# Graph mixer rebuilt: token-major on TensorE, upper triangle with column sums, gate groups of two pairs

**Profile.** How to read it: one execution, slowest core, us unless ns; L and a number is a source line. 1 busy time by engine, 2 the same in 40 slices (tenths; PEclk the granted TensorE clock), 3 DMA queues, 4 the chain that set the end, 5 groups by cost and what they waited for, 6 DMA issues and landing times. The chain is left out here.

```text
span 654.0 us, 11454 instructions
## 1 busy us (share of the span) xinstructions
PE 571.8 (87%) x4173; PEld 316.7 (48%) x4173; DVE 392.7 (60%) x733; ACT 292.2 (45%) x568; POOL 212.8 (33%) x237
## 2 busy tenths in 40 slices
PE   6799999999799999717968958779999989899996
PEld 3377776566344444215646312555556636334442
DVE  6999999710275677515013376438467753757775
ACT  2745282122346444415973844234554431464441
POOL 6540000010000799601021173000069960006994
PEclk9899989999979999956988988898999999899999
DMA  3620000000005936020162290500684500049461
GB/s 45 161 52 1 1 0 2 0 1 1 1 1 108 211 80 129 1 33 14 27 181 47 51 210 23 142 0 2 131 174 92 127 4 1 2 93 211 94 130 32
DMA packets 52420, 42.71 MB, mean 65 GB/s; under 512 B 21585, under 2 KB 37969, under 8 KB 52369
## 3 DMA queue, kind: packets, MB, share of 16 engines
q1 hardware_dynamic: 51489, 41.24, 29.4%
q10 hardware_dynamic: 880, 0.79, 0.6%
HBM read 39.00 MB, written 0.98 MB: 61 GB/s over the span
## 5 line engine op out<-in xcount | busy, mean ns | idle before, releaser
L389 PE MATMUL ps<-xn,wu 64*64 64x512 f32 x1664 | 217.7, 612 | 0.9 <-ACT area L470 0.9
L655 DVE TENSOR_TENSOR area<-ps,area 128x512 f32<-128x512 f32 x192 | 123.6, 685 | 76.1 <-PE ps L389 73.0
L542 POOL TENSOR_TENSOR X<-X,area 128x512 f32<-128x512 f32 x69 | 88.1, 1276 | 219.0 <-DVE area L670 213.6
L470 ACT ACTIVATE area<-ps 128x512 f32<-128x512 f32 x192 | 104.2, 595 | 119.1 <-PE ps L389 118.9
L389 PEld LDWEIGHTS ps<-xn,wu 64*64 64x64 f32 x1664 | 89.1, 137 | 96.9 <-issue 48.0
L405 PE MATMUL ps<-area,wd 64*64 64x512 f32 x448 | 117.4, 601 | 12.3 <-DVE area L667 8.0
L414 PE MATMUL ps<-area,wd 64*64 64x512 f32 x448 | 117.5, 602 | 0.2
L1124 DVE SCALAR_TENSOR_TENSOR area<-area 128x256 f32<-128x256 f32 x236 | 104.5, 518 | 0.5
L769 PE MATMUL ps<-R 128*128 128x512 f32 x252 | 67.3, 429 | 1.5 <-ACT area L954 1.5
L405 PEld LDWEIGHTS ps<-area,wd 64*64 64x64 f32 x448 | 30.3, 133 | 63.5 <-issue 22.0
L769 PEld LDWEIGHTS ps<-R 128*128 128x128 f32 x252 | 48.8, 195 | 18.3 <-ACT area L954 1.6
(11 more groups left out here) (259 smaller groups left out, 603.4 us busy)
## 6 DMA issues: line engine op xcount, KB each, us to landing
R<-gates SPq DMA_DIRECT2D x56, 512.0 KB, 6.9
wu<-in_L_ffn_w SPq DMA_DIRECT2D x48, 128.0 KB, 2.8
wd<-in_L_ffn_w SPq DMA_DIRECT2D x12, 128.0 KB, 2.6
wu<-in_L_ffn_W SPq DMA_DIRECT2D x4, 128.0 KB, 2.9
out<-X SPq DMA_DIRECT2D x4, 128.0 KB, 2.4
area<-area SPq DMA_DIRECT2D x1, 508.0 KB
area<-area SPq DMA_DIRECT2D x1, 448.0 KB
gates<-gT SPq DMA_DIRECT2D x6, 64.0 KB, 1.6
```

Of the source, the lines that this page charges most:

```text
L389: mm = nc.tensor.matmul(ps[cols, bank, :], wu[rows, wb, e, k, cols], xn[rows, g * CH:(g + 1) * CH], start=True, stop=True, tile_position=( ...
L470: nc.scalar.activation(act_s[:, half, :], ps[:, h1_bank(l, p, half), :], ACT.Silu)\
L542: nc.gpsimd.tensor_tensor(X[:, g * CH:(g + 1) * CH], X[:, g * CH:(g + 1) * CH], tmp[:, q % TR, :], ALU.add)\
L655: nc.vector.tensor_tensor(hid[:, u % HR, :], ps[:, half, :], act_s[:, half, :], ALU.mult)\
```

**Starting point.**

- median of 3 runs: 655.47 us (655.22 to 656.23)
- the profiled execution's own time: 655.95 us
- its span in the profile: 654.0 us
- TensorE busy: 571.8 us, 87%
- VectorE busy: 392.7 us, 60%
- ScalarE busy: 292.2 us, 45%
- GpSimd busy: 212.8 us, 33%
- mean granted TensorE clock: 0.934

**Reference program.**

```python
# _L1_conv_ref (graph mixer); N = Bs * Hs * Ws = 2048, Cs = 64
X = x.reshape(Cs, N).T                       # token-major view of the same memory
dist = |db| + |dh| + |dw|                    # distance of two tokens on the (b, h, w) grid
A = (dist == 1) + eye(N)
nrm = maximum(sqrt(sum(X * X, axis=1)), 1e-8)
sim = X @ X.T / (nrm[:, None] * nrm[None, :])
m = (A + sim) * 0.5
d = exp(diagonal(m) - logsumexp(m, axis=1))
out = relu(X * d[:, None]).reshape(Bs, Cs, Hs, Ws)

# _L1_ffn_ref (8 experts, top 2): for each expert e, summed over e
h = gelu(xf @ W1[e] + b1[e], approximate=False)
acc = acc + cw[:, e, None] * (h @ W2[e] + b2[e])
```

**Change tried.** The graph mixer no longer moves its data by DMA between the two layouts. TensorE transposes the layer norm's result directly, strided copies put it in token order, and the result is turned back by matmuls that select every fourth row. The tokens are stored in another order, so the neighbour products use other shifts (with two more small adjacency matrices, Cdiag and Cshift), and their sources are contiguous. The cosines are plain fp32 products of 64 rows, with two pieces at a time on the two halves of the array, and only from the diagonal tile on; the exponentials go to SBUF, and VectorE adds each row of tiles into one accumulator whose columns TensorE sums. The gates are loaded in groups of two pairs, and in the GELU layer VectorE adds the first eight pairs to X. Warm-up matmuls of the mixer go from 24 to 10.

```diff
-GROUP = 4
+GROUP, WGROUP = 2, 4
+EGROUPS = EARLY // GROUP
...
-WARM0, WARM_GRAPH = 4, 24
+WARM0, WARM_GRAPH = 4, 10
...
+EB = 3
...
-            for k in order if l == GELU_LAYER else (2, 0, 3, 1, *order[4:]):
+            for k in order if l == GELU_LAYER else (4, 0, 5, 1, 6, 2, 7, 3, *order[8:]):
                 slot, e, g = gates_at(l, k)[0], k * GROUP % E, k * GROUP // E
-                if k >= 4:
-                    sp.wait_ge(S("y_weighed"), YBASE[l] + (k - 1) * GROUP - EARLY)
+                if k >= 2 * EGROUPS:
+                    sp.wait_ge(S("y_weighed"), YBASE[l] + (k - EGROUPS + 1) * GROUP - EARLY)
...
+            def add_early(q):
+                dve.wait_ge(S("y_scaled"), EARLY * l + q + 1)
+                if q:
+                    dve.wait_ge(S("added_gelu"), q)
+                nc.vector.tensor_tensor(X[:, 0:CH], X[:, 0:CH], ysb[:, q, :], ALU.add)\
+                    .then_inc(S("added_gelu") if q < EARLY - 1 else S("x_updated"), 1)
...
+                    if q:
+                        add_early(q - 1)
+                add_early(EARLY - 1)
...
         def graph_sync(sp):
-            z_load(sp, 0)
-            sp.wait_ge(S("zd_done"), 4)
+            sp.wait_ge(S("zn_done"), 2)
             sp.wait_ge(S("zeroed"), 1)
-            sp.dma_start(Zh[0:P - 1], Zd[1:P, :, 0, :]).then_inc(S("shifted"), 16)
-            sp.dma_start(Zb[0:P - IMG], Zd[IMG:P, :, 0, :]).then_inc(S("shifted"), 16)
+            last = P - IMG
+            for dst, src in ((Zh[0:last], Zn[1:last + 1]), (Zh[last:P - 1], Zn[last + 1:P])):
+                sp.dma_start(dst, src).then_inc(S("shifted_w"), 16)
+            for dst, src in ((Zb[0:last], Zn[IMG:P]), (Zb[last:P, 0::2], Zn[0:IMG, 1::2])):
+                sp.dma_start(dst, src).then_inc(S("shifted_h"), 16)
             ffn_load(sp, 2)
...
+        def cos_pieces(i):
+            pieces = 4 if i < NT // 2 else 2
+            return pieces, (NTOK - i * P) // pieces
+        def column_sum(pe, m):
+            pe.wait_ge(S("col_added"), m - 1)
+            nc.tensor.matmul(ps[:, 3, m:m + 1], colacc[:, m * P:(m + 1) * P], one, start=True, stop=True)\
+                .then_inc(S("col_summed"), 1)
         def graph_tensor(pe):
             ln_tensor(pe, 2)
-            pe.wait_ge(S("z_loaded"), 16 * B)
-            for i in range(NT):
-                mm = nc.tensor.transpose(ps[:, 4 + i // 8, (i % 8) * C:(i % 8 + 1) * C], Z[:, i::NT], ident[0:C, 0:C])
-                if i % 8 == 7:
+            for b in range(BLOCKS):
+                pe.wait_ge(S("ln_done"), 2 * 2 + b // 4 + 1)
+                mm = nc.tensor.transpose(ps[:, 6 + b // 4, b % 4 * P:(b % 4 + 1) * P], xn[:, b * P:(b + 1) * P], ident[:])
+                if b % 4 == 3:
                     mm.then_inc(S("zt_turned"), 1)
             for i in range(NT):
-                pe.wait_ge(S("zd_done"), 2 * (i // 8) + 2)
-                mm = nc.tensor.transpose(ps[:, i // 4, (i % 4) * P:(i % 4 + 1) * P],
-                                         Zd[:, i].rearrange("p a r -> p (a r)"), ident[:])
+                pe.wait_ge(S("zn_done"), i // 8 + 1)
+                for a in range(2):
+                    mm = nc.tensor.matmul(ps[64 * a:64 * a + 64, i // 4, (i % 4) * P:(i % 4 + 1) * P], Zn[:, i, :], ident[:],
+                                          start=True, stop=True, tile_position=(0, 64 * a))
                 if i % 4 == 3:
                     mm.then_inc(S("zn_turned"), 1)
+            pe.wait_ge(S("zn_copied_act"), 2)
+            pe.wait_ge(S("zn_copied_dve"), 2)
             for i in range(NT):
                 if i >= 2:
                     pe.wait_ge(S("exp_done"), i - 1)
...
+                pieces, n = cos_pieces(i)
+                for k in range(pieces):
+                    rows = slice(64 * (k % 2), 64 * (k % 2) + 64)
+                    mm = nc.tensor.matmul(ps[:, 4 * (i % 2) + k, 0:n], ZN[rows, i * P:(i + 1) * P],
+                                          ZN[rows, i * P + k * n:i * P + (k + 1) * n], start=True, stop=True,
+                                          tile_position=(64 * (k % 2), 0))
                 mm.then_inc(S("cos_done"), 1)
+                if i >= 9:
+                    for m in range(2 * i - 17, 2 * i - 15):
+                        column_sum(pe, m)
+            for m in range(15, NT):
+                column_sum(pe, m)
             pe.wait_ge(S("nbr_ready"), 1)
             pe.wait_ge(S("exp_done"), NT)
-            for n, (m, v) in enumerate(((Hadj, dots[:, 1, :]), (Badj, dots[:, 2, :]), (ident[:], nbr))):
-                mm = nc.tensor.matmul(ps[:, 0, 0:NT], m, v, start=(n == 0), stop=(n == 2))
+            out = ps[:, 0, 0:NT]
+            for n, (o, m, v) in enumerate(((out, Hadj, dots[:, 1, :]), (out, Badj, dots[:, 2, :]), (out, ident[:], nbr),
+                                           (out[:, 0::2], Cdiag, dots[:, 2, 0::2]), (out[:, 1::2], Cshift, dots[:, 2, 0::2]))):
+                mm = nc.tensor.matmul(o, m, v, start=(n == 0), stop=(n == 4))
             mm.then_inc(S("nbr_done"), 1)
-            keep_warm(WARM_GRAPH, 7)
+            keep_warm(WARM_GRAPH, 6)
+            tiles = yt.rearrange("p (a j s r) -> p a s j r", a=2, j=J, s=2)
+            for ch in range(NCH):
+                pe.wait_ge(S("graph_out"), ch + 1)
+                out = ps[:, 4 + ch, :].rearrange("p (j q r) -> p j q r", j=2, q=4)
+                for q in range(4):
+                    for c in range(4):
+                        mm = nc.tensor.matmul(out[32 * c:32 * c + 32, :, q, :], ident[:, q::4],
+                                              tiles[:, c // 2, c % 2, 2 * ch:2 * ch + 2, :], start=True, stop=True,
+                                              tile_position=(0, 32 * c))
+                mm.then_inc(S("graph_turned"), 1)
+        def zt_piece(j, h):
+            return Zt[:, h::2, :].rearrange("p l (a j m) -> p j a m l", a=2, j=J)[:, j]
+        def turned_piece(j, h):
+            return ps[:, 6 + j // 2, :].rearrange("p (j s a m l) -> p j s a m l", j=2, s=2, a=2, m=B)[:, j % 2, h]
         def graph_scalar(act):
             ln_scalar(act, 2)
...
+            act.wait_ge(S("zt_turned"), 1)
+            for j in range(2):
+                for h in range(2):
+                    nc.scalar.activation(zt_piece(j, h), turned_piece(j, h), ACT.Copy).then_inc(S("zt_copied"), 1)
+            act.wait_ge(S("zt_copied"), 8)
+            nc.scalar.activation(zsq, Zt, ACT.Square).then_inc(S("zt_done"), 1)
             act.wait_ge(S("ss_done"), 1)
             nc.scalar.activation(nrm, ss, ACT.Sqrt).then_inc(S("nrm_done"), 1)
-            for n in range(4):
+            for n in (0, 2):
                 act.wait_ge(S("zn_turned"), n + 1)
-                cols = slice(n * CH, (n + 1) * CH)
-                nc.scalar.activation(HH[:, cols], ps[:, n, :], ACT.Copy).then_inc(S("hh_done"), 1)
-                nc.scalar.activation(HL[0:C, cols], ps[0:C, n, :], ACT.Copy).then_inc(S("hl_done"), 1)
+                nc.scalar.activation(ZN[:, n * CH:(n + 1) * CH], ps[:, n, :], ACT.Copy).then_inc(S("zn_copied_act"), 1)
             for i in range(NT):
                 act.wait_ge(S("cos_done"), i + 1)
-                nc.scalar.activation(ps[:, 4 * (i % 2):4 * (i % 2) + 4, :], ps[:, 4 * (i % 2):4 * (i % 2) + 4, :],
+                pieces, n = cos_pieces(i)
+                if i > EB:
+                    act.wait_ge(S("col_added"), i - EB)
+                out = (ebuf[:, i % EB] if i else colacc)[:, 0:NTOK - i * P]
+                nc.scalar.activation(out.rearrange("p (k n) -> p k n", n=n), ps[:, 4 * (i % 2):4 * (i % 2) + pieces, 0:n],
                                      ACT.Exp, scale=0.5, accum_out=S0[:, i:i + 1]).then_inc(S("exp_done"), 1)
                 if i == NT - 4:
+                    act.wait_ge(S("self_dot"), 1)
                     act.wait_ge(S("dots_done"), 1)
                     nc.scalar.activation(dots[:], dots[:], ACT.Exp, scale=0.5).then_inc(S("dots_exp"), 1)
-            z_store(act, 1)
         def graph_gpsimd(pool):
             pool.wait_ge(S("x_updated"), xdone(2))
             nc.gpsimd.memset(Zh, 0.0)
             nc.gpsimd.memset(Zb, 0.0)
             nc.gpsimd.memset(dots[:], 0.0)
+            nc.gpsimd.memset(one, 1.0)
             nc.gpsimd.memset(Hadj, 0.0)
+            nc.gpsimd.memset(Cdiag, 0.0)
+            nc.gpsimd.memset(Cshift, 0.0)
             nc.gpsimd.memset(Badj, 0.0).then_inc(S("zeroed"), 1)
             pool.wait_ge(S("zeroed"), 1)
             hv = Hadj.rearrange("p (g q) -> p g q", q=IMG)
+            last = P - IMG
+            for t, at in ((Cdiag, last), (Cshift, 0)):
+                nc.gpsimd.affine_select(out=t[:, at:at + IMG], in_=t[:, at:at + IMG], compare_op=ALU.not_equal, fill=1.0,
+                                        base=-last, pattern=[[-1, IMG]], channel_multiplier=1).then_inc(S("wrap_adj"), 1)
             for cols in (slice(0, IMG - 1), slice(1, IMG)):
```

(111 more changed lines are left out.)

38 lines of the change are left out of this document (1 added, 37 removed).

**Effect.** Run time went down by 3.7%.

| | before | changed |
|---|---|---|
| median | 656.15 us (5 runs, 655.22 to 656.91) | 632.81 us (5 runs, 628.54 to 633.70) |
| ratio, 95% interval | | 0.9632 (0.9609 to 0.9655) |
| a second set | 657.01 us (7 runs) | 630.19 us (4 runs, 628.00 to 634.61), 0.9598 (0.9542 to 0.9654) |
| profiled execution: its time, its span | 655.95, 654.0 us | 628.54, 626.3 us |
| mean granted TensorE clock in it | 0.934 | 0.947 |

A forecast was written before the change was run, and what follows sets the result against it. The prediction saw the graph stage as a serial chain with no engine full. From 655.5 it took 27 us there and 4 in the GELU layer, adding 1 for TensorE's clock: 625.5, so 625, range 616 to 634.

The forecast's parts named there:

- The start: Graph mixer, before the exponentials: transposes directly follow the layer norm, bringing the first exponential near 293.5, 11 us earlier.
- The loop: Graph mixer's exponentials: ScalarE needs about 20 us instead of 38; VectorE ends near 318.5, 24.5 us earlier than before.
- no limit: Graph mixer's exponentials: TensorE would not bound them, busy 24.6 us with 208 64x64 fp32 matmuls, half the pairwise products gone.
- The way out: Graph mixer's end: small vector steps, four 256-column products, transposes and one add from PSUM, about 6 us instead of 9.
- The GELU layer: Gate groups of half the size land first 3 to 4 us sooner; 4 us taken as the gain.
- at no loss: GELU layer: VectorE alone, weighing and adding, needs about 1.45 us a pair, no more than before.
- the 1 us allowed for the clock: TensorE's clock, slower after the lighter exponential loop, gives back 1 us of the gain.

**Why the prediction was right about the gain, and 8 us too low.**

The prediction said 625 us with a range of 616 to 634; 632.81 was measured, a gain of 23.3 us where 30.5 had been summed. The main cause of the gain is that the graph mixer's serial chain got shorter by 24.0 us in one trace and 22.6 in another, out of 79.4. It came in two parts: about 10 us from the DMA that changed the layout in front of the first transposes, and about 14 us from the loop of exponentials.

**The start: right.** The prediction took 11 us for transposing straight from the layer norm's result; 9.9 were measured. Putting only the removed transfers back, with TensorE waiting for them, moved the first exponential from 21.0 to 31.9 us behind the layer norm and the time from 630.2 to 642.8 us. Putting back copies of the same size that kept each row on its partition cost only 3.8 us. What was slow was the shape: each slow transfer wrote 64 rows of 1 KB into 8 partitions, at 50 to 100 GB/s, where the plain copy ran at 154 to 246. The Trainium skill, SBUF — State Buffer, section "Door 1: the DMA port swizzle", has the bandwidth of a transfer depend on how many of SBUF's 16 ports its partitions reach, at about 27 GB/s a port; eight neighbouring partitions reach two, so an estimate from that page is 54 GB/s for one such transfer. The traces come near it, with two queues at once: together they moved 50 to 100 GB/s for most of the time before, and 50 to 73 with the transfers put back. No run here separates the ports from other effects of the same shape; what the runs show is that the shape, and not the size, was slow.

**The loop: right in size, incomplete in cause.** The prediction had ScalarE's work fall from 38 to 20 us, and VectorE's column additions end the loop 25 us after the first exponential. The loop took 24.3 us, with VectorE busy for 20.3 of them. TensorE, which the prediction called no limit, was close behind: busy for 21.8, with 0.9 us in which ScalarE waited for it. But the 38 us were the length of the loop and not ScalarE's work: the 16 exponentials of 1.86 us are 29.8, and 8.4 us lay between them. So the prediction booked the whole gain on the halved rows. With all 2,048 columns put back the loop took 32.5 us, not 38.2: the halved rows are worth 8.2 us and 5.7 come from elsewhere. Of these, 2.7 us were a wait for the neighbour products, which GpSimd could finish only after a wait of 30.2 us for shifted copies, the first of which moved at 18 GB/s; the rest is ScalarE waiting less for TensorE inside the loop, 1.4 us in place of 4.3, and of those 4.3 another 1.35 came right behind that stop. The prediction did not read the wait of 2.7 us, nor that of GpSimd. Had the shifted copies stayed as they were, GpSimd's 30.2 us would have lasted longer than the new loop; that is an estimate from the two traces and was not tried. The Trainium skill, DMA: Bandwidth & Descriptors, section "Why a DMA increments its semaphore by 16 and not by 1", says that the number of DMA engines is the largest one up to 16 that divides the slowest dimension of both sides, and names 127 partitions as a case of one engine. The trace agrees: the slow copy had 127 partitions and took 8.0% of the time of 16 engines, near the 6.3% of one; the one behind it had 112 partitions and the same pieces of 256 bytes and landed in under 4 us. The change cuts the 127 into 112 and 15 and also makes the rows contiguous, and the copies land in under 4 us.

**The way out: wrong.** This is the step that failed: "about 6 us where it was about 9". From the end of the last exponential to the layer norm's last matmul it took 10.0 us in one trace and 11.4 in the other, and 10.2 before. From the end of the last exponential to the first vector step on the denominators it is now 3.1 us (318.8 to 321.9) and was 1.5 (343.1 to 344.6): the last column sums and five small products stand where three products stood (the profile shows each fp32 product as two records, ten where six stood), at a granted clock of 0.50. From there to the first add to X it is 4.7 us and was 5.3, so dropping the eight DMAs is worth almost nothing: ten warm-up matmuls hold TensorE until 325.4, while the first input of its turn has been ready since about 323.5. With the warm-up left out the turn started at 323.3 but ran at half clock, and the mixer took the same 55.4 us. With all 2,048 columns put back, and so no column sums, TensorE came to the small products at its full clock, 260 ns a record in place of 368, and the way out took 8.5 us. The prediction named the vector steps and the transposes, and put nothing on the small products, the column sums and the warm-up matmuls that TensorE runs between them at half clock, a level that the trace of before already had at this place (0.50 from 343.0 to 346.5).

**The GELU layer: wrong in size.** The prediction took 4 us; the layer is 2.5 us shorter in one trace and 0.5 in the other. With groups of four restored it took 55.1 us against 52.4 and 54.4, and the kernel 632.9 us. Smaller groups let the first weighing start 5.7 to 6.8 us after the first issue instead of 7.5, so 0.7 to 1.8 us sooner and not 3 to 4. That VectorE can take over GpSimd's additions at no loss was right: it weighs and adds the first eight pairs in 11.6 us, where weighing alone took 11.4 beside GpSimd.

**The rest.** The traces show two places of the miss of about 8 us: 3 us that the way out did not give, and 1.5 to 3.5 us of the GELU layer's 4. The third is that executions differ by more than the 1 us allowed for the clock: the first trace is of the fastest run of its set, 4.3 us below the median, and none was taken at the median, so what a run of 632.8 us spends more is known only in part. The unedited changed kernel ran from 628.0 to 634.6 us in all its runs. Its two traces, 2.6 us apart, differ by 1.4 us in the graph mixer, 2.0 in the GELU layer and 0.8 in the mixer behind it, each at a lower granted clock in the longer trace (0.76 for 0.78, 0.87 for 0.90, 0.94 for 1.00), and give 1.7 back in the first layer and the third FFN.

**What to carry to other kernels.**

A DMA within SBUF on a critical chain is to be priced by its rows' rate, not by its bytes: 512 KB cost about 10 us here when eight rows went into one partition, and 3.8 us when each stayed on its own. When a loop is shortened, every wait hidden inside it must be listed first, as a wait of 30 us on another engine can become the new end. A serial tail of small steps keeps its length when its DMAs are replaced by matmuls at half clock, so count those matmuls at the clock that the profile shows in that place.

**What the runs showed of the hardware.**

- The same 512 KB within SBUF, in the same eight transfers of 64 rows of 1 KB, moved at 154 to 246 GB/s when each row stayed on its partition and at 50 to 100 GB/s when eight rows went into one.
- A copy of 508 KB from 127 partitions in pieces of 256 bytes moved at 18 GB/s with 8.0% of the DMA engines' time, and held the issue of the next for 27.8 us; that one, of 448 KB from 112 partitions and with the same pieces, landed in under 4 us, while the queue moved some 200 GB/s together with weight loads. With the shifted copies in contiguous rows, and the first one cut into 112 and 15 partitions, they landed 3.5 to 3.8 us after their issue.
- VectorE multiplying two SBUF operands beside GpSimd's additions in SBUF took 1,746 ns in the median and GpSimd 1,527; alone VectorE took 744 ns, and GpSimd's fastest addition of this size took 1,272.
- Ten warm-up matmuls raised the granted clock before the turn back in one execution (1.00 from 325.4 to 327.4) and not in another (0.55 there), in the same kernel.
- Each fp32 product of the program stands in the profile as two matmul records: the 48 pieces of the cosines as 96, the 64 of the full square as 128.
